# Inverse stage: both halves of the second tile of sign rows filled by transfers

### Which function is being tuned?

```python
x = x + _L0_conv_ref(_gn(x), L0_conv_weight, L0_conv_bias)
x = x + _L1_conv_ref(_gn(x), L1_conv_weight, L1_conv_gamma, L1_conv_beta, L1_conv_running_mean, L1_conv_running_var)

def _L1_conv_ref(x, weight, gamma, beta, running_mean, running_var):
    xb = _binarize_act(x)          # the sign of x
    wb = _binarize_weight(weight)  # the sign of the weight
    out = lax.conv_general_dilated(xb, wb, window_strides=(1, 1), padding=((1, 1), (1, 1)), dimension_numbers=('NCHW', 'OIHW', 'NCHW'))
    inv = gamma / jnp.sqrt(running_var + EPS)
    out = out * inv[None, :, None, None] + (beta - running_mean * inv)[None, :, None, None]
    return jax.nn.relu(out)
```

### What was edited?

In the inverse stage lanes 0 to 63 of `split` are no longer copied by VectorE. SyncE's queue issues a transfer for them, from `whole`, ahead of the one that fills lanes 64 to 127. The semaphore `copied` gives way to `level`, one for each place of the ring, on which the convolution waits: for its own chunk in the first half, for the next chunk's in the second. The transfer takes all W + 2 columns, where the copy took W.

```diff
-        copied, raised = sem("copied"), [sem(f"raised{i}") for i in range(RING)]
+        level, raised = ([sem(f"{n}{i}") for i in range(RING)] for n in ("level", "raised"))
...
                     sp.wait_ge(signed, chunks_before(j, i, k) + 1)
+                    sp.dma_start(split[0:64, at:at + CB, :].rearrange("p n w -> p (n w)"),
+                                 whole[0:64, at:at + CB, :].rearrange("p n w -> p (n w)")).then_inc(level[k % RING], 16)
                     sp.dma_start(split[64:128, at + 1:at + 1 + fit, :].rearrange("p n w -> p (n w)"),
                                  whole[64:128, at:at + fit, :].rearrange("p n w -> p (n w)")).then_inc(raised[k % RING], 16)
...
-                def copy_rows(j, i, k):
-
-                    n = chunks_before(j, i, k)
-                    at = (k % RING) * CB
-                    dve.wait_ge(signed, n + 1)
-                    nc.vector.tensor_copy(split[0:64, at:at + CB, 1:1 + W], whole[0:64, at:at + CB, 1:1 + W]).then_inc(copied, 1)
...
-                    if there(1):
-                        copy_rows(*at(1))
...
+                    turns = 2 * (2 * j + i) + k // RING + 1
                     if q == 0:
-                        turns = 2 * (2 * j + i) + k // RING + 1
                         pe.wait_ge(raised[k % RING], 16 * turns if k % RING < RING - 1 else 16 * turns + 16 * (2 * j + i + 1))
-                        pe.wait_ge(copied, chunks_before(j, i, k) + 1)
+                        pe.wait_ge(level[k % RING], 16 * turns)
                     elif k + 1 < CHUNKS:
-                        pe.wait_ge(copied, chunks_before(j, i, k) + 2)
+                        pe.wait_ge(level[(k + 1) % RING], 16 * turns + 16 * (k % RING == RING - 1))
```

### What did one profiled run look like?

One profiled execution on the slowest core, in us unless ns is written; L12 is line 12 of the kernel. 1 busy time (PEld: TensorE's weight loads), 2 busy tenths in 40 slices (PEclk: granted clock), 3 DMA queues, 4 the chain that ended last, 5 costly groups with the idle time before them and its releaser, 6 DMA issues. The chain is left out here.

```text
span 2210.3 us, 62373 instructions
## 1 busy us (share of the span) xinstructions
PE 1425.1 (64%) x24886; PEld 1016.9 (46%) x24886; DVE 1798.9 (81%) x3009; ACT 1373.0 (62%) x1315; POOL 709.0 (32%) x309
## 2 busy tenths in 40 slices
PE   0035666656666574444546888788777878887875
PEld 0035656556555574443544444344444444444442
DVE  7699999999999992111658999899898989988986
ACT  1477777877777872110974666576666657666664
POOL 0067777777777772000002101112110121121000
PEclk9987777777777877555557999999999999999998
DMA  7955655556555657786128999999999999999999
GB/s 310 361 214 192 213 198 188 195 191 212 190 189 199 208 175 233 237 272 207 71 105 162 291 316 309 317 303 321 284 322 275 308 312 311 313 304 311 308 312 264
DMA packets 422176, 552.90 MB, mean 250 GB/s; under 512 B 33552, under 2 KB 330640, under 8 KB 418832
## 3 DMA queue, kind: packets, MB, share of 16 engines
q1 hardware_dynamic: 277520, 405.57, 60.3%
q10 hardware_dynamic: 144384, 143.31, 20.5%
HBM read 346.53 MB, written 168.96 MB: 233 GB/s over the span
## 5 line engine op out<-in xcount | busy, mean ns | idle before, releaser
L1126 ACT ACTIVATE act_out<-c_ps,bn_shift,inv 128x1024 f32<-128x1024 f32 x256 | 307.1, 1205 | 343.8 <-PE c_ps L1206 231.3
L431 POOL TENSOR_TENSOR g_lo<-x_or_w,g_hi 128x3584 f16<-128x3584 f32 x64 | 448.6, 7010 | 18.4 <-DVE g_hi L361 15.1
L1206 PE MATMUL c_ps<-whole,taps 128*32 128x512 bf16 x3120 | 412.3, 394 | 60.4 <-DMA split<-whole 55.8
L1206 PE MATMUL c_ps<-split,taps 128*32 128x512 bf16 (+2 forms) x3168 | 412.8, 388 | 0.0
L1068 DVE SCALAR_TENSOR_TENSOR y<-w_ps,out_scale,y 128x512 f32<-128x512 f32 x512 | 359.3, 739 | 46.2 <-PE w_ps L1178 41.5
L1178 PE MATMUL w_ps<-iw,zrow 128*128 128x256 f16 (+1 forms) x2048 | 300.1, 284 | 132.3 <-DVE zrow L1016 65.8
L978 POOL TENSOR_TENSOR zin<-z_raw,nothing 128x1024 f16<-128x1024 f16 (+1 forms) x45 | 154.0, 3450 | 720.3 <-DMA z_raw<-zfreq 670.6
L452 ACT ACTIVATE x_or_w<-x_or_w,shift,rstd 128x1024 f32<-128x1024 f32 x256 | 296.8, 1230 | 137.2 <-POOL shift L425 137.2
L1075 DVE SCALAR_TENSOR_TENSOR y<-act_out,cols,y 128x1024 f32<-128x1024 f32 x256 | 339.5, 1327 | 6.8 <-ACT act_out L1126 6.8
L332 DVE BATCH_NORM_STATS2 st<-x_or_w 128x6 f32<-128x512 f32 x512 | 309.3, 676 | 12.7 <-DMA x_or_w<-x 12.7
L1178 PEld LDWEIGHTS w_ps<-iw,zrow 128*128 128x128 f16 (+1 forms) x2048 | 178.8, 101 | 269.1 <-DVE y L1068 138.4
(11 more groups left out here) (85 smaller groups left out, 1849.2 us busy)
## 6 DMA issues: line engine op xcount, KB each, us to landing
x_or_w<-x SPq DMA_DIRECT2D x64, 2048.0 KB, 9.3
y<-x SPq DMA_DIRECT2D x512, 256.0 KB, 6.9
out<-y ACTq DMA_DIRECT2D x512, 256.0 KB, 7.2
x_or_w<-w_pairs SPq DMA_DIRECT2D x64, 512.0 KB, 7.1
split<-whole SPq DMA_DIRECT2D x96, 258.0 KB, 7.8
s<-spec SPq DMA_DIRECT2D x64, 260.0 KB, 4.5
wt<-w SPq DMA_DIRECT2D x8, 2048.0 KB, 22.8
w_pairs<-w_piece SPq DMA_DIRECT2D x16, 1024.0 KB, 4.1
```

The source lines that it names most:

```text
L431: nc.gpsimd.tensor_tensor(g_lo[:, k % 2, LO_DVE:UC, :], xin[:, k, LO_DVE:UC, :], g_hi[:, k % 2, LO_DVE:UC, :], ALU.subtract).then_inc(lo_p ...
L1126: nc.scalar.activation(act_out[:, q, :, :], c_ps[q][:, :, :], ACT.Relu, bias=shift[:, :], scale=inv[:, :]).then_inc(relu_done, 1)
L1206: ins = nc.tensor.matmul(c_ps[q][32 * r:32 * r + 32, to:to + m, :], taps[lanes, r, kx, :], tile[lanes, b:b + m, kx:kx + W], start=kx == 0, ...
```

### What were the times without the change?

| what | value |
|---|---|
| median of 3 executions | 2208.7 us (2208.02 to 2210.7) |
| the profiled execution, its own time | 2212.09 us |
| its span in the profile | 2210.3 us |
| VectorE (DVE) busy | 1798.9 us, 81% |
| TensorE (PE) busy | 1425.1 us, 64% |
| ScalarE (ACT) busy | 1373.0 us, 62% |
| GpSimd (POOL) busy | 709.0 us, 32% |
| moved by DMA | 552.90 MB, mean 250 GB/s |

### Did it help?

New time over old: 1.0681, so slower.

The changed kernel took 2359.1 us (median of 4 executions, 2357.2 to 2366.0) against 2208.4 us for the kernel before beside it: 1.0681 times as long, 95% interval 1.0645 to 1.0718, or 151 us more. The forecast was 2288 us, between 2225 and 2345. The direction was right, the size was not.

A forecast was written before the change was run, and what follows sets the result against it. The prediction took DMA transfers to set the inverse stage's mean pace. Added bytes cost +50 to +110 us and VectorE's saved time gave little back; it took +80 us, for 2288 us, between 2225 and 2345.

The forecast's parts named there:

- The transfer has its price: Inverse stage: the added 0.264 MB a chunk costs +50 to +110 us over 128 chunks.
- VectorE's time gives little back: Inverse stage: the 0.60 us a chunk taken from VectorE are off the path that sets the mean pace.
- that case: Rival, inverse stage: VectorE sets the pace, up to 77 us come off, about 2140 us; chance of over 0.2% faster 0.11.
- The rate of the busy DMA engines: Inverse stage, 1300 to 2100 us: 16 engines busy in every slice at 308 GB/s, slices 251 to 332, read as ceiling.
- lower case: Inverse stage: transfers hold about 325 GB/s when pressed, 2.70 MB take 8.31 us in place of 7.92, +50 us.
- upper case: Inverse stage: at the mean rate of 308 GB/s the added 0.264 MB cost 0.86 us a chunk, +110 us.
- The second half's new wait: Convolution's second half waits for the next chunk's transfer, where it waited for a copy; named, given no size.
- The +80 us: Whole change, over 128 chunks: the loss taken between +50 and +110 us, with little back from VectorE.

### Why the prediction missed

The main cause of the measured outcome is a wait that the change moved from a copy to a transfer. The second half of a chunk's convolution reads one row of the next chunk's lower lanes. In the kernel before VectorE had that row copied in time. In the change it comes with a transfer that SyncE's queue issues behind loads of x, which wait for stores to land. With the copy kept and an equal transfer added that nobody reads, the kernel took 2272.9 us; with the convolution made to wait for that transfer too, 2369.1; with the wait for the next chunk's dropped again and that for the own chunk's kept, 2274.8. So this one wait costs 94 us of the 151 (86 by the ratios of these runs to the kernel before, 1.0698 and 1.0308). In the changed kernel itself, with that one row copied by VectorE, 2359.1 us fell to 2268.3. The added transfer (62 us) and the wait (94 us), less what VectorE's copies were worth (5 us), add up to the 151 us.

Point by point:

- **The transfer has its price, and VectorE's time gives little back: right.** The forecast priced 0.264 MB a chunk at 50 to 110 us over 128 chunks. The transfer that nobody reads cost 62 us (ratio 1.0270, 1.0247 to 1.0294), near the lower of the two, where the forecast took 80. An eighth of its bytes cost 19 us, so most is bytes, and some 12 us are the issue, its place and its packets. VectorE's copies left out entirely, with nothing in their place, the kernel took 2205.2 us (0.9975, 0.9952 to 0.9999): 5 us, where 0.60 us on the chain in each of 128 chunks would be 77 us. (The forecast named about 2140 us for that case; 77 us off 2208.7 are 2132.)
- **The rate of the busy DMA engines was read as the transfers' ceiling: half right.** With the transfer that nobody reads added, the mean rate rose from 308 to 320 GB/s and a chunk took 8.42 us, close to the forecast's lower case (325 GB/s, 8.31 us); its upper case, a rate that stays at 308, missed. In the changed kernel the rate fell to 291, while the 16 engines were busy in all 40 slices each time. The forecast had no case in which the transfers come late and the rate falls, because it took the busy share for a full queue.
- **The second half's new wait was named and not priced: the step that failed.** The forecast said that this half now waits for the next chunk's transfer where it waited for a copy, and put no term for it in the sum. In its place the runs showed 94 us for this wait, more than the transfer. The +80 us were not too low for what they priced; the term for the wait was missing. The range ended at 2345 us, 14 us short.

Why so dear: the transfer is part of a ring. It lands, the convolution runs, a store lands, loads of x are issued into its place, and behind them the transfer of a later chunk. A turn does not take more time in the changed kernel (29.0 us in one stretch, against 32.6 us in a stretch of the kernel before); most of it is the landing of two transfers (7.9 and 11.7 us, against 10.3 and 9.0 us). But through the first half of the convolution, which needs its own chunk, a turn carries four chunks, 8.1 us each; through the second half, which needs the next, it carries three, 9.7 us each. The means of an 800 us window are 7.9 and 9.3, as the ring does not hold all of the time. That the wait for the next chunk is the cause is shown by the runs; that it acts by three chunks a turn instead of four is read from such stretches and the order of the code. In line with it, all waits of the changed kernel's matmuls for these transfers in that window stand ahead of second halves, and all of the kernel before ahead of first halves.

The Trainium skill, "DMA: Bandwidth & Descriptors", section "Rules for kernel authors", says to issue a transfer early and to wait on its semaphore late. The runs agree, and give the price: waiting for the transfer issued a step earlier cost nothing measurable (2274.8 against 2272.9 us, 1.0308 against 1.0270), waiting for the following one 94 us. The earlier one was a light test, as the same half already waited for the transfer issued just behind it.

A part of the changed kernel's turn is TensorE's clock. Granted clock (PEclk, in parts of full speed) and busy times of the changed kernel ahead of the 4.25 us wait, in it, and in the 2.7 us after:

```profile
1706.00:1710.50 4.50, 4.50 (x51) 2.55 (x48) 3.50 (x4) 3.98 (x3) 0.59 (x1) 1.00 1.07 283
1711.00:1715.80 4.80, 0.62 (x6) 0.29 (x3) 4.80 (x4) 1.17 (x1) 4.80 (x2) 1.00 1.08 334
1715.80:1718.50 2.70, 2.64 (x24) 0.79 (x24) 0.73 (x1) 0.00 (x0) 2.70 (x2) 0.50 1.09 353
```

After the wait the clock is 0.50, 1.2 GHz in place of 2.4, and the 24 matmuls take 2.75 us, where the 24 of a half chunk took 1.44 to 1.48 us in the kernel before at 1.00. This 1.3 us followed the wait; no run took it apart from it. It is not new with the change: the kernel before has stretches at 0.50 too, and over 1300 to 2100 us its mean granted clock is 0.95, against 0.89 in the changed kernel.

### What carries over to other kernels?

When work moves from an engine to a transfer, list each reader of the result and ask for each how many chunks ahead its transfer is issued; a single row that the previous chunk reads can cost more than all the bytes. Where issue, landing, compute, store and load form a ring that holds the kernel, its time divided by the number of chunks in one turn is the pace, and a wait that takes one chunk off that number is a term of its own in the sum. DMA engines that are busy in every slice are no proof of a full queue: compare the bytes per second between runs.

### What did the runs show of the hardware?

- Busy DMA engines have no fixed rate at the same mix. In two kernels with the same transfers, all 40 slices at 90% busy or more, the mean rate was 320 GB/s, and 290 when the convolution also waited for the added transfer. In the kernel before, without that transfer, it was 308.
- A pause of 4.25 us of TensorE was followed by a granted clock of 0.50, and the next half chunk's matmuls took 2.75 us in place of 1.44 to 1.48. The Trainium skill, "TensorE: Matmul & The Clock Gate", section "Part 1: The HAM clock gate", says that the array falls back to 1.2 GHz when it has been idle; the trace agrees, with 0.50.
